# A second block's norm, transposes and projections placed inside the first block's front and units

### Which function is being tuned?

```python
# attn_block(x): D=512, 8 heads, 32 wide for q and k, 64 wide for v
h_in = rmsnorm(x) ; q, k, v, o_pre = h_in @ (wq, wk, wv, w_og)
i_pre, f_pre = soft_cap(h_in @ (w_ig, w_fg) + b)
F = cumsum(log_sigmoid(f_pre)) ; Dm = F_i - F_j + i_pre_j  (causal) ; m = max_j Dm
C = (q k^T / sqrt(dqk)) * exp(Dm - m) ; n = max(|sum_j C|, exp(-m))
h = (C / n) v ; h_out = sigmoid(o_pre) * rmsnorm_per_head(h)
x1 = x + h_out @ w_out
return x1 + (silu(h2 @ w_gate) * (h2 @ w_up)) @ w_down      # h2 = rmsnorm(x1), 2048 wide
# ghost_ffn(x): the same kind of MLP, 1376 wide, its weights are lut[idx]
```

### What does the change do?

The second block's rows are loaded at the start, into a buffer of their own, and its norm and transposes are put into the first block's front. Its gate logits and its q, k and v projections stand between the first block's units, one to each unit. The q (`th`), k and v results and the row buffers go to memory of their own, so that both blocks' values exist at once. After the units come the last v projections, the gate rows, the output projection of the first block and the four o projections. The raw MLP tiles 0 and 1 are loaded later, once the v projections are done, into the four-slot buffer. In the loop, the reload of the o weights stands at the start of a block's tiles instead of at the end of the block before.

```diff
+            act.dma_start(xn_first, x[TOK:2 * TOK, :].rearrange("(i p) n -> p i n", p=P)).then_inc(ld_x[1], 16)
...
# TensorE, front
+                    if n == 6 and here(at, FIRST):
+                        x_T(FIRST, 0, xn_first)
+                        x_T(FIRST, 1, xn_first)
+                factors(at)
+                if here(at, FIRST):
+                    x_T(FIRST, 2, xn_first)
+                    x_T(FIRST, 3, xn_first)
...
# TensorE, units of the first block
             for u in range(UNITS):
                 if u + 1 < UNITS:
                     unit_1(FIRST, u + 1)
+                if u == 0:
+                    gates(SECOND)
+                elif u < 7:
+                    proj(SECOND, u - 1)
+                if u == 2:
+                    natural(SECOND)
+                if 3 <= u < 7:
+                    q_k_T(SECOND, u - 3)
                 unit_2(FIRST, u)
                 unit_3(FIRST, u)
                 if u in (3, 5, 7):
                     ho_T(FIRST, u // 2 - 1)
-                if u in (4, 5):
-                    for i in (0, 1):
-                        x_T(FIRST, 2 * (u - 4) + i, xn_first)
-
-            front(SECOND)
+            proj(SECOND, 6)
+            proj(SECOND, 7)
+            gate_rows(SECOND)
+            ho_T(FIRST, NB - 1)
+            proj(SECOND, 8)
+            for i in range(NB):
+                out_proj(FIRST, i)
+            proj(SECOND, 9)
+            for i in range(NB):
+                h2_T(FIRST, i)
+            factors(SECOND)
+            proj(SECOND, 10)
+            proj(SECOND, 11)
             tiles(SECOND)
...
# ScalarE, units of the first block (logits, qk, gate_logs, qkT_, v: the parts of the front before)
+                    if u == 1:
+                        logits(at)
+                    if u == 2:
+                        qk(at, 0)
+                    if u == 3:
+                        qk(at, 1)
+                        gate_logs(at)
+                    if u in (4, 5, 6, 7):
+                        qkT_(at, u - 4)
+                    if u in (4, 5):
+                        qk(at, u - 2)
+                    if u in (6, 7):
+                        v(at, u - 6)
...
# VectorE, front and units of the first block
+                if here(at, FIRST):
+                    ln_square(FIRST)
+                    ln_apply(FIRST, xn_first, 1)
...
-                    if u == 1:
-                        ln_stats(at, x_raw, 1, 16)
                     if u == 2:
-                        ln_square(at)
-                    if u == 3:
-                        ln_apply(at, xn_first, 1, x_raw)
+                        gate_sums(SECOND)
                     if u in (4, 6):
                         ho_T(at, u // 2 - 2)
-                    if u in (5, 6):
-                        for i in (0, 1):
-                            x_T(at, 2 * (u - 5) + i)
...
+                ho_T(at, NB - 1)
+                gate_maxima(SECOND)
+                x1_(at, 0)
+                gate_factors(SECOND)
+                for i in range(1, NB):
+                    x1_(at, i)
+                for i in range(NB):
+                    h2_(at, i)
...
+            ln_stats(FIRST, xn_first, 1, 16)
             front(FIRST)
             units_first()
-            front(SECOND)
             tiles(SECOND)
```

More of the change, by code:

```diff
@@ L172, in program @@
             pass
-        with nc.sbuf_tensor("raw_mlp", [P, 4, 3 * D], f32) as raw_mlp:
+        with nc.sbuf_tensor("raw_mlp", [P, 4, 4 * D], f32) as raw_mlp:
             pass
@@ L188, in program @@
         hm = sb("hm", [P, TOK])
+        with nc.sbuf_tensor("kn_first", [P, NB, H * DQ], f32) as kn_first:
+            pass
         HH = [sb(f"hidden_{s}", [P, TOK], f32r) for s in ("hi", "lo")]
@@ L455, in ho_bank, with pj_bank @@
         def ho_bank(at, i):
-            return A if not here(at, FIRST) else GB if i < NB - 1 else ACC[3]
+            return A if not here(at, FIRST) else UB if i < NB - 1 else GB
+        def pj_bank(at, n):
+            return ACC[2 + n % 2] if here(at, SECOND) and n < 2 * NB else AB[n % 2]
         def raw_w(kind, k):
@@ L577, in _ @@
             store_vo(2)
-            wait(sp, vec_ln, FIRST, 0, f"xn{NB - 1}")
-            load_mlp(0)
             wait(sp, vec_xT, FIRST, NB - 1, "lo")
             store_xt(1, XH[1])
+            sp.wait_ge(st_vo, 64)
+            wait(sp, pe_v, SECOND, NB - 1)
+            for m in (0, 1):
+                load_mlp(m)
             wait(sp, vec_x1, FIRST, NB - 1, "x1")
             sp.dma_start(rows_of(x1_rows, 0), XN[0][:]).then_inc(st_x1, 16)
-            sp.wait_ge(mlp_lo[1], 1)
-            load_mlp(1)
-            sp.wait_ge(st_vo, 64)
             wait(sp, pe_o, SECOND, NB - 1)
-            for m in (2, 3, 4):
+            for m in (2, 3):
                 load_mlp(m)
@@ L600, in tiles @@
                             store_dn(t - 1)
-                        if 2 <= t and t + 3 < NM:
+                        if 1 <= t and t + 3 < NM:
                             load_mlp(t + 3)
@@ L764, in q_k_T @@
                     tiles_left(pe, MLP.gated, at)
[L765 to L768, removed]
+                transposes(GB, [qn(at, i)[:, g * P:(g + 1) * P] for g in range(G)]
+                           + [kn_(at)[:, i, g * P:(g + 1) * P] for g in range(G)], pe_qkT)
             def unit_1(at, u):
@@ L820, in ho_T @@
                     wait(pe, vec_unit, at, min(2 * i + 2, UNITS - 1), "heads")
-                elif i and i < NB - 1:
+                elif i == 0:
+                    wait(pe, vec_rows, SECOND, 0, "summed")
+                elif i < NB - 1:
                     wait(pe, vec_hoT, at, i - 1, "lo")
+                else:
+                    wait(pe, act_qkT, SECOND, NB - 1, "k")
                 f = hn[:, :, :].rearrange("p h d -> p (h d)")
@@ L831, in out_proj @@
                         wait(pe, vec_unit, at, UNITS - 1, "update")
+                        wait(pe, act_v, SECOND, NB - 1)
                         pe.wait_ge(pool_w, 2)
@@ L913, in down, with gates @@
                 mm.then_inc(of.down.sem, 1)
-            def front(at):
+            def gates(at):
                 if here(at, FIRST):
@@ L919, in front @@
                 tiles_left(pe, MLP.hm, at)
+                if here(at, SECOND):
+                    wait(pe, vec_rows, FIRST, 0, "factors")
                 for k in range(KT):
@@ L923, in front, with natural @@
                 mm.then_inc(pe_gates.sem, 1)
[L924 to L927, removed]
+            def natural(at):
                 wait(pe, act_gates, at, 0, "logits")
@@ L930, in front, with gate_rows @@
                 for i in range(NB):
-                    mm = pe.transpose(UB[:, i * 4 * H:(i + 1) * 4 * H], gts[:, toks(i)], ident[0:4 * H, 0:4 * H])
+                    mm = pe.transpose(UB[:, i * 4 * H:(i + 1) * 4 * H], gts(at)[:, toks(i)], ident[0:4 * H, 0:4 * H])
                 mm.then_inc(pe_gates.sem, 1)
-                proj(at, 1)
+            def gate_rows(at):
+                wait(pe, act_gates, at, 0, "log")
                 if here(at, SECOND):
[L935 to L944, removed]
+                    wait(pe, vec_hoT, FIRST, NB - 2, "lo")
                 pe.sem_inc(pe_passed, 1)
@@ L948, in front, with factors @@
                 mm.then_inc(pe_gates.sem, 1)
[L949 to L956, removed]
+            def factors(at):
                 wait(pe, act_gates, at, 0, "exps")
@@ L967, in front @@
                 mm.then_inc(pe_gates.sem, 1)
+            def front(at):
+                gates(at)
+                if not here(at, FIRST):
+                    pe.wait_ge(mlp_lo[1], NM)
+                    down(MLP, previous(previous(at)), NM - 1, NM - 1)
+                proj(at, 0)
+                natural(at)
+                proj(at, 1)
+                q_k_T(at, 0)
+                proj(at, 2)
+                q_k_T(at, 1)
+                proj(at, 3)
+                gate_rows(at)
+                q_k_T(at, 2)
+                proj(at, 4)
+                q_k_T(at, 3)
+                for n in range(5, 9):
+                    proj(at, n)
+                    if n == 6 and here(at, FIRST):
[5 more added lines that the diff above has]
+                    x_T(FIRST, 3, xn_first)
                 for n in range(9, 12):
@@ L1158, in _ @@
             act.wait_ge(vec_const, 7)
[L1160 to L1186, removed]
-                    act.activation(qn[:, i % 2, :], AB[i % 2][:, 0:H * DQ], ACT.Copy, scale=R1[:, 1, i:i + 1])\
-                        .then_inc(act_qk.sem, 1)
-                    act.activation(kn[:, i, :], AB[i % 2][:, H * DQ:], ACT.Copy, scale=R1[:, 0, i:i + 1])\
-                        .then_inc(act_qk.sem, 1)
-                def qkT_(i):
-                    wait(act, pe_qkT, at, i)
-                    for z in range(2):
-                        act.activation(qkT[:, z, :, i * P:(i + 1) * P],
-                                       GB[:, z * G * P:(z + 1) * G * P].rearrange("p (g n) -> p g n", g=G),
```

(236 more changed lines are left out.)

190 lines of the change are left out of this document (87 added, 103 removed).

### What does the profiler show before the change?

The page is one execution under the profiler, slowest core; times in us unless marked ns, Lnnn a source line. Parts: engine busy times, 40 slices in busy tenths (PEclk is TensorE's granted clock), DMA queues, the critical chain, the costliest instruction groups (busy, mean ns, idle before and its releaser), DMA issues.

```text
span 2501.1 us, 33077 instructions
## 1 busy us (share of the span) xinstructions
PE 2425.6 (97%) x11376; PEld 1953.9 (78%) x11376; DVE 1255.8 (50%) x2209; ACT 915.5 (37%) x1683; POOL 611.8 (24%) x498
## 2 busy tenths in 40 slices
PE   7699999999999999999999999999999999999999
PEld 5477787787777777777777777878888888888887
DVE  5766635774675566467466657744222222222222
ACT  5243235445444444545353554554111111111111
POOL 2326442321322222122123213222111111111111
PEclk9699999999999999999999999999999999999999
DMA  4126572564456256445534734676768767867865
GB/s 157 59 70 234 205 295 98 177 217 168 154 195 241 106 176 230 162 155 194 216 135 164 272 129 150 213 290 223 262 242 288 269 239 272 284 236 261 288 220 200
DMA packets 115657, 509.39 MB, mean 204 GB/s; under 512 B 11136, under 2 KB 11136, under 8 KB 80160
## 3 DMA queue, kind: packets, MB, share of 16 engines
q1 hardware_dynamic: 109344, 495.94, 55.7%
q10 hardware_dynamic: 6144, 11.27, 1.4%
HBM read 419.48 MB, written 87.69 MB: 203 GB/s over the span
## 4 chain that ended last, share of the span: by engine, by line
PE 86%; DVE 8%; issue 2%; ACT 2%; DMA 1%; POOL 1%; DVEq 0%; SPq 0%; ACTq 0%; POOLq 0%
PE gate_bank L721 21%; PE up_bank L721 21%; PE acc L909 14%; PE bank_a L721 7%; PE acc L912 7%; PE bank_b L721 7%; PE bank_b L794 2%; PE bank_a L805 2%; DVE look_w L1486 1%; PE bank_b L802 1%; PE bank_a L756 1%; PE gate_bank L756 1%; ACT look_w L1135 1%; DVE hn L1712 1%; DVE st L1392 1%
## 5 line engine op out<-in xcount | busy, mean ns | idle before, releaser
L721 PE MATMUL up_bank<-act_hi,gud 128*128 128x512 f32 x1728 | 591.8, 403 | 0.0
L721 PE MATMUL gate_bank<-act_hi,gud 128*128 128x512 f32 x1728 | 576.2, 394 | 6.8 <-DMA gud<-mlp_parts 4.8
L1958 POOL TENSOR_TENSOR hidden_lo<-hm,hidden_hi 128x512 fp32r<-128x512 f32 x216 | 282.1, 1306 | 1145.4 <-ACT hidden_hi L1061 1145.4
L909 PE MATMUL acc<-gud,hidden_hi 128*128 128x512 f32 x1728 | 437.1, 395 | 0.9 <-ACT hidden_hi L1061 0.9
L1491 DVE SCALAR_TENSOR_TENSOR th<-th,gate_bank 128x512 f32<-128x512 f32 x216 | 147.9, 685 | 521.5 <-ACT th L1056 521.5
L1061 ACT ACTIVATE hidden_hi<-hm 128x512 fp32r<-128x512 f32 x216 | 135.9, 629 | 695.6 <-PE acc L912 684.7
L721 PEld LDWEIGHTS up_bank<-act_hi,gud 128*128 128x128 f32 x1728 | 324.6, 188 | 81.0 <-issue 13.5
L721 PEld LDWEIGHTS gate_bank<-act_hi,gud 128*128 128x128 f32 x1728 | 325.3, 188 | 79.7 <-DMA gud<-mlp_parts 5.2
L909 PEld LDWEIGHTS acc<-gud,hidden_hi 128*128 128x128 f32 x1728 | 320.0, 189 | 67.8 <-issue 3.5
L721 PE MATMUL up_bank<-act_lo,gud 128*128 128x512 f32 x864 | 337.7, 391 | 0.0
L721 PE MATMUL gate_bank<-act_lo,gud 128*128 128x512 f32 x864 | 337.6, 391 | 0.0
(11 more groups left out here) (286 smaller groups left out, 2979.2 us busy)
## 6 DMA issues: line engine op xcount, KB each, us to landing
gud<-mlp_parts SPq DMA_DIRECT2D x112, 1024.0 KB, 5.0
gud<-ghost_parts SPq DMA_DIRECT2D x88, 1024.0 KB, 5.3
gud<-mlp_parts SPq DMA_DIRECT2D x112, 512.0 KB, 3.7
gud<-ghost_parts SPq DMA_DIRECT2D x88, 512.0 KB, 4.2
ghost_parts<-look_w SPq DMA_DIRECT2D x35, 512.0 KB, 3.4
mlp_parts<-gud SPq DMA_DIRECT2D x16, 1024.0 KB, 3.9
vo_w_hi<-vo_parts SPq DMA_DIRECT2D x14, 1024.0 KB, 6.4
vo_w_lo<-vo_parts SPq DMA_DIRECT2D x14, 1024.0 KB, 9.4
```

The lines of the kernel that those rows point to most:

```text
L721: mm = pe.matmul(dst, l[a], r[c], start=first and k == 0 and n == 0, stop=last and k == len(lhs) - 1 and n == 2)
L909: pe.matmul(ACC[i][:], HH[0][:, toks(i)], W3[:, z, 2, n, :], start=t == 0 and n == 0, stop=False)
L1958: pool.tensor_tensor(HH[1][:], hm[:], HH[0][:].bitcast(f32), ALU.subtract).then_inc(of.low.sem, 1)
```

### What were the times without the change?

| what | before |
| --- | --- |
| timed, median of 3 | 2504.74 us |
| profiled execution, own time | 2502.98 us |
| its span | 2501.1 us |
| PE busy | 2425.6 us (97%) |
| DVE busy | 1255.8 us (50%) |
| ACT busy | 915.5 us (37%) |
| POOL busy | 611.8 us (24%) |
| PE in the 40 slices of the span | 7, 6, then 9 in all but one of them at the start: `7699999...` |

### What was expected?

TensorE was taken to bound the kernel nearly everywhere except in the first block's units (61 to 124.5 us). Terms of -17 + 6 + 2.5, near -9 us, gave 2496 us, 8 times in 10 between 2486 and 2505.

### Faster or slower?

About level: a run takes 0.41% less time than it did.

The changed kernel takes 2494.88 us, the median of 7 runs (2492.32 to 2495.47), against 2504.74 us before (2502.78 to 2505.68, 7 runs). The ratio is 0.9959, with a 95% interval of 0.9949 to 0.9968: 9.9 us or 0.4% faster. The profiled execution took 2492.32 us, the quickest of the seven, and its span is 2490.2 us, 10.9 us under the span before.

What follows compares the result with a forecast made beforehand.

Steps and rivals of the forecast that it cites:

- The stretch behind the units: After the first block's units: VectorE's chain makes it about 37 us where 54 stood, 17 us gained.
- The four pieces: VectorE's chain behind the units: last norm 7 us, maxima 6, x1 9, h2 with its scales and lows 8.
- The units: First block's units: about 70 us instead of 64, with norm work gone from VectorE's chain and projections put in.
- a projection between a unit's scores and the products that use them: First block's units: 2.7 us added in full, four times; the wait for weights hides only part of the others.
- ScalarE's change of table: First block's units: the gate logarithms change ScalarE's table between two units' exponentials, costing about 3 us.
- a higher clock: First block's units: a higher clock in the filled stretch gives some 3 us back.
- The first front: Before the units: grows 2 to 3 us by four transposes, a little waiting for VectorE and one more megabyte.
- The moved reload of the o weights: In the loop: the moved reload should change nothing.

### Why was the prediction right, and where it was not?

The forecast was 2496 us, and 2494.88 us were measured. The direction and the main mechanism held: in the first block's units TensorE was idle for 25.8 of 65.0 us at a granted clock of 0.71, and the second block's work was moved into that stretch. **The main cause of the gain is that fill.** With the gates and six projections put back behind the units and all else as in the change, the kernel took 2509.8 instead of 2494.9 us. In the traces the fill made the units 6.8 us longer and the stretch behind them 26.9 us shorter. That run's stretch was worse than it had to be (66.6 us, where the kernel before took 54.5 us for as many matmuls), so an estimate by the kernel before, 54.5 - 39.7 - 6.8, gives the fill some 8 us. The norm and transposes moved to the front are what makes the fill possible, and brought little by themselves: without the fill they made the units 6.7 us shorter, and in the same run the units began 5.4 us later (64.86 instead of 59.49 us).

Point by point:

- **The stretch behind the units: 17 us gained by forecast, 14.8 us measured** (54.5 to 39.7 us). The forecast took VectorE's chain as the bound and 37 us for the stretch. The four pieces that it names (7, 6, 9 and 8 us) add up to 30; nothing in it says what the other 7 are. VectorE does bound the stretch up to the second norm: its list runs without a pause from 141.6 us on, and TensorE waits 3.6 us for the norm's rows, until 160.4 us. Behind that stand 10 us of TensorE's own, the transposes and the last two projections, up to the first MLP tile at 170.4 us. The granted clock is 0.88 instead of 0.97, which the forecast left out.
- **The units: 6 us longer by forecast, 0.2 us measured. This step failed in its size.** One half was right: with the norm off VectorE and nothing put in, the units shrank by 6.7 us, to 58.3, where 6 were forecast. The other half was wrong: a projection between a unit's scores and the products that use them (`unit_2`) was taken to cost its full 2.7 us in every second unit, ScalarE's change of table 3 us, and a higher clock to give 3 us back, in sum 12 us for the fill. It cost 6.8 us for about 20.8 us of work. 5.3 us of it ran in idle time, and 8.7 us came back, on balance, because the units' own matmuls ran faster at a granted clock of 0.89 instead of 0.66. The two table loads, 1.28 us each, stand between the units and TensorE waited for ScalarE no longer than before (2.7 and 0.9 us). The forecast counted the price of the new work and put what it does to the old work far too low. The Trainium skill, "TensorE: Matmul & The Clock Gate", section "Part 1: The HAM clock gate", has the clock at one of two levels, 1.2 and 2.4 GHz, by how busy the engine has been. These windows agree as far as they go: with the fill TensorE was busy for 51.3 of 65.1 us at a mean granted clock of 0.89, without it for 39.2 of 58.3 us at 0.66. The opposite theory, that a clock so raised is worth the filling by itself, does not hold either: six groups of matmuls put into the kernel before, whose result nobody uses, raised the clock from 0.71 to 0.82 and lengthened the units by 8.8 us.
- **The first front: 2 to 3 us longer by forecast, 6.2 us measured.** The units began at 65.65 instead of 59.49 us. The transposes cost 1.7 us, near what was counted, a slower first projection 0.9 us, and a late start 3.6 us. The megabyte of rows was counted as little waiting, but it delays the 32 KB of gate weights with which everything begins: they landed in 6.8 instead of 3.4 us, and TensorE started at 14.10 instead of 10.53 us. With the load issued later they landed in 4.1 us, TensorE started at 11.37 us, and the kernel took 2491.3 us. The Trainium skill, "DMA: Bandwidth & Descriptors", section "Queues, rings and completion order", says that each DMA engine takes packets from its queues in turn. The landing times fit that, 6.8 us beside the megabyte and 3.4 and 4.1 us without it; the packets themselves were not looked at.
- **The moved reload of the o weights: nothing by forecast, 4.5 us measured.** This step failed outright. Made alone, in the kernel before, this edit brought 2500.6 from 2505.1 us. The row was in the page: matmuls waited 4.8 us for MLP weights, once. The forecast looked at the fronts, where the reload is hidden, and not at the last tiles, which have none: there the queue waited 6.8 us for a store before it could issue the reload, and the MLP weights stood behind it. The edit leaves that last reload out altogether, and the wait is gone.

The sum came out right by luck, because errors cancelled. Forecast: -17 + 6 + 2.5, near -9. By the traces: -14.8 + 0.2 + 6.2, which is -8.4 (8.5 at the first MLP tile), then -4.5 for the reload; the 9.9 us timed leave about 3 us that were lost elsewhere. In the traces, whose spans are 10.9 us apart, a loss lies in the loop, where the changed kernel was 3.4 us slower between the first MLP tile and the sixth front of the loop (8.5 us ahead at 170 us, 5.1 us at 1419 us); from there to the end, with the reload gone, it gained 5.8 us. Their cause was not settled.

### What carries over to other kernels?

Work put into a stretch in which TensorE waits at a lowered clock is paid for in part by the idle time and in part by the old matmuls that run faster; measure both, busy time and clock, before pricing it at its full length. It was not free here: 20.8 us of moved work cost 6.8 us, and 16.4 us of useless work 8.8 us. Whatever is moved to the start of a kernel competes with the small load on which the start depends: issue it behind that load's use. In an in-order issue queue, ask of each transfer what it waits for and what stands behind it, and look for the one place where nothing hides it.

### What did the runs show that was not expected?

TensorE pauses at the head of the loop's second and third pass, and the profile shows nothing that it waits for: 2.80 and 2.98 us before the change, 3.26 and 2.89 us after it, 4.97 and 3.70 us in the kernel with the added matmuls. Some of the matmuls behind the pause then take about 0.63 instead of 0.39 us, in the changed kernel at 1205 us as well, before it not. The segment of the loop that begins at the third pass took 212.2 us in the kernel before and with the reload moved alone, 214.1 us in the changed one and 214.0 us in both variants of it (without the fill, and with the rows loaded later), and 217.5 us with the added matmuls, at the same instructions of the loop. So a few microseconds of a total can come from places that an edit at the start never touched. That the three versions of the changed kernel agree speaks against chance, but with one trace of each kernel the cause stays open.
